# The first graph layer computed in one pass over tiles of 42 nodes x 3 relations, and the sort of the second layer shared otherwise between two engines

## What was changed

Layer 0 becomes one stage. Node tiles have 42 nodes instead of 128, and a one-hot matrix has 42 x 3 = 126 columns, a node and a relation each. There are 480 slots in 12 chunks of 40 (5 groups of 8); GpSimd gathers 59 groups, the last with one slot, into a ring of nine group buffers. A chunk's scores go through the scans at once with all three relations on the partitions (120), and its rows are summed while the next chunk is gathered. The sums stand in SBUF (`acc`) and are merged into tiles of 128 nodes at the end. The spill, `l0_softmax` and `sum_stage` are gone. The masks of the scans (`first_slots`, `first_chains`, `later_slots`) are now computed at the start of `l0_edges`. `rank` stays in `l0_edges` in another form. All 400 columns of the sort are done in layer 1's `gather_sum`, eight a group; ScalarE makes the long operand of six of them, VectorE that of two. The search for the slots' tiles at the very start is done otherwise too (an indirect DMA of 128 rows in place of a count over 24 borders). The core of the diff:

```diff
-KL0, KL1 = 3, 6
+KL1, KA1 = 8, 6
 VW = D + H
 WIN = 9
+TB = P // NREL
+Q0 = TB * NREL
+T0 = -(-N // TB)
+RB0, NB0 = 40, 12
+RW0 = RB0 * NREL
+NS0 = RB0 * NB0
+assert NS0 >= ET + T0 - 1
+GC0 = RB0 // G
+LW0 = 2 * H
+RWD = D + LW0 + 1
+AW = D + NREL * H
...
+                if k >= KA1:
+                    ins = v.tensor_scalar(t[0:EP, LW:LN], iota_ns[0:EP, :], phi[:, e:e + 1], None, ALU.is_equal)
...
-            for k, e in enumerate(cols):
+            for k, e in enumerate(cols[0:KA1]):
...
-        COLS0 = {n: range((n - RANK0) * KL0, (n - RANK0 + 1) * KL0) for n in range(RANK0, NG)}
+        COLS1 = {n: range(n * KL1, min((n + 1) * KL1, EC)) for n in range(-(-EC // KL1))}
...
-                        sp.dma_start(spill[:, n * G * P:(n + 1) * G * P].rearrange("p (k d) -> p k d", k=G),
-                                     rows_b[n % 4][:, :, 0:D]).then_inc(s_sp[n % 4], 16)
...
-        l0_softmax()
-        sum_stage("m0", WT, CSf, XC, l0_combine, combine_sp=l0_combine_sp)
...
+        NG0 = -(-(ET + T0 - 1) // G)
+        LAST0 = ET + T0 - 1 - (NG0 - 1) * G
+        NR0 = 9
+        ring = A1[:, 0:NR0 * G * RWD].rearrange("p (s w) -> p s w", w=RWD)
+        ring_b = [ring[:, G * k:G * (k + 1), :] for k in range(NR0)]
...
+                    for n in range(NG0):
+                        if n >= NR0:
+                            g.wait_ge(s_sum, n - NR0 + 1)
+                        for k in range(G if n < NG0 - 1 else LAST0):
+                            s = n * G + k
+                            g.indirect_dma_start(out=ring_b[n % NR0][:, k, 0:WA0], out_offset=None, in_=tab0,
+                                                 in_offset=bass.IndirectOffsetOnAxis(ap=i0[:, s:s + 1], axis=0)
+                                                 ).then_inc(s_rows[n % NR0], 16)
...
+                    def sums(m):
+                        pe.load(sum_regs, offI0[0:1, m * G:(m + 1) * G])
+                        offs = [pe.snap(r, min_val=0, max_val=1024 + 2 * RWD) for r in sum_regs]
+                        sw = SUMW[m % 2]
+                        if m >= 2:
+                            pe.wait_ge(s_fl, m - 1)
+                        for b in range(3):
+                            pe.matmul(sw[:, b, 0:3 * RWD], zeros[:, 0:Q0 // 2].bitcast(BF16), zeros[:, 0:206].bitcast(BF16)[:, 0:3 * RWD],
+                                      start=True, stop=False, skip_group_check=True)
+                        pe.wait_ge(s_oh, m + 1)
+                        pe.wait_ge(s_wt, m + 1)
+                        flat = sw.rearrange("p a n -> p (a n)")
+                        for k in range(G):
+                            last = pe.matmul(flat[:, ds(offs[k], RWD)], oh_b[m % 2][:, k * Q0:(k + 1) * Q0],
+                                             ring_b[m % NR0][:, k, :], start=False, stop=False, skip_group_check=True)
+                        last.then_inc(s_sum, 1)
...
+                    for T in range(NT):
+                        use = parts_of(T)
+                        pe.wait_ge(s_U, 1 + sum(use[-1] >= b for _, b in PIECES[:-1]))
+                        if T == 24:
+                            pe.wait_ge(s_ev, 1)
+                        out = ps[:, T // 3 % 8, T % 3 * AW:(T % 3 + 1) * AW]
+                        for t in use:
+                            o = P - (TB * t - P * T)
+                            ins = pe.matmul(out, pick[0:Q0, o:o + P], acc_t[:, t, :], start=t == use[0], stop=t == use[-1])
+                        if T % 3 == 2 or T == NT - 1:
...
+                    def scores(n):
+                        c, j = n // GC0, n % GC0
+                        v.wait_ge(s_look, n + 1)
+                        v.wait_ge(s_rows[n % NR0], 16 * (G * (n // NR0 + 1) if n < NG0 - 1 else G * (n // NR0) + LAST0))
+                        look, e = LOOK, E_b[c % 2][:, j * G:(j + 1) * G, :]
+                        v.tensor_copy(e[:, :, H:2 * H], look[:, :, 0:H])
+                        v.tensor_tensor(TS, look[:, :, H:2 * H], ring_b[n % NR0][:, :, D:D + H], ALU.add).then_inc(s_use, 1)
+                        v.wait_ge(s_use, n + 1)
+                        do(v.scalar_tensor_tensor(e[:, :, 0:H], TS, 0.2, TS, ALU.mult, ALU.max))
+                        do(v.tensor_tensor(XS[:, :, j * G:(j + 1) * G, :], bc(e[:, :, 0:H].unsqueeze(1), [P, NREL, G, H]),
+                                           bc(e[:, :, H:2 * H].unsqueeze(1), [P, NREL, G, H]), ALU.max))
+
+                    def weigh(m):
+                        rows = ring_b[m % NR0]
+                        vq = rows[:, :, 0:D].rearrange("p k (h c) -> p k h c", c=C)
+                        v.wait_ge(s_wc, m + 1)
+                        v.tensor_tensor(vq, vq, bc(rows[:, :, D:D + H].unsqueeze(3), [P, G, H, C]), ALU.mult).then_inc(s_wt, 1)
+
+                    def flush(m, at):
+                        v.wait_ge(s_sum, m + 1)
+                        sums = SUMW[m % 2][:, :, 0:3 * RWD].rearrange("p a (t w) -> p a t w", t=3)
+                        to = acc[:, ds(at, WIN * AW)].rearrange("p (a t w) -> p a t w", a=3, t=3)[:, :, :, 0:RWD]
+                        v.tensor_tensor(to, to, sums, ALU.add).then_inc(s_fl, 1)
+                        v.wait_ge(s_fl, m + 1)
+
+                    def scan(c, back):
+                        src, dst = (Y0, M0) if back else (X0, Y0)
+                        pen = (pen0_b if back else pen0_f)[:, c]
+                        st = -1 if back else 1
+                        e = P - 1 if back else 0
+
+                        def runs():
+                            for h in range(H):
+                                ins = v.tensor_tensor_scan(dst[:, h, ::st], pen[:, ::st], src[:, h, ::st], -BIG, ALU.add, ALU.max)
+                            do(ins)
+
+                        cols = slice(c * RB0, (c + 1) * RB0)
+                        runs()
+                        vp.give(v.nop())
+                        pv.take(v)
+                        for r in range(NREL):
+                            got = ps[0:H, SCR, r * RB0:(r + 1) * RB0]
+                            if back:
+                                ins = v.tensor_tensor_scan(CCb[:, r, 0:RB0][:, ::-1], pch0_b[:, cols][:, ::-1], got[:, ::-1], -BIG,
+                                                           ALU.add, ALU.max)
+                            else:
+                                ins = v.tensor_tensor_scan(CCf[:, r, 1:RB0 + 1], pch0_f[:, cols], got, CCf[:, r, 0:1], ALU.add, ALU.max)
+                        do(ins)
+                        CC, pca = (CCb[:, :, 1:RB0 + 1], pca0_b) if back else (CCf[:, :, 0:RB0], pca0_f)
+                        do(v.tensor_tensor(CR, CC, bc(pca[:, cols].unsqueeze(1), [H, NREL, RB0]), ALU.add))
+                        vp.give(v.nop())
+                        if not back:
+                            do(v.tensor_copy(CCf[:, :, 0:1], CCf[:, :, RB0:RB0 + 1]))
+                        pv.take(v)
+                        CI = (CIb if back else CIf)[0:RW0]
+                        do(v.tensor_copy(CI, ps[0:RW0, SCR, 0:H]))
+                        do(v.tensor_tensor(src[:, :, e], src[:, :, e], CI, ALU.max))
+                        runs()
+
+                    def weights(c):
+                        vp.give(v.nop())
+                        typ = bc(tpen[:, c].unsqueeze(1), [RW0, H, P])
+                        pv.take(v)
+                        do(v.tensor_tensor(X0, ps[0:RW0, SCR, :].rearrange("p (h e) -> p h e", h=H), typ, ALU.add))
+                        scan(c, False)
+                        scan(c, True)
+                        do(v.tensor_tensor(X0, M0, typ, ALU.add))
+                        vp.give(v.nop())
+                        do(v.tensor_tensor(DIF[0:RW0], CIf[0:RW0], M0[:, :, 0], ALU.subtract))
+                        do(v.tensor_scalar(DIF[0:RW0], DIF[0:RW0], 0.0, None, ALU.min))
+                        if c:
+                            do(v.tensor_scalar(ROW, iota_row[0:RW0, 0:Q0], SEAM[0:RW0, c:c + 1], None, ALU.is_equal))
+                        pv.take(v)
+                        do(v.tensor_reduce(MC, ps[:, SCR, 0:H * RW0].rearrange("p (h r s) -> p s h r", h=H, r=NREL), AX, ALU.max))
+                        e = E_b[c % 2].rearrange("p s (k h) -> p s k h", k=2)
+                        v.tensor_tensor(e, e, bc(MC.unsqueeze(2), [P, RB0, 2, H]), ALU.subtract).then_inc(s_x1, 1)
+                        v.wait_ge(s_e1, 2 * c + 1)
+                        if c:
+                            do(v.tensor_scalar(DIF[0:RW0], DIF[0:RW0], -1.0, None, ALU.add))
+                            vp.give(v.nop())
+                            pv.take(v)
+                            do(v.tensor_scalar(FAC[0:Q0], ps[0:Q0, SCR, 480:480 + H], 1.0, None, ALU.add))
+                            v.load(cross_reg, baseI0[0:1, 64 + c:65 + c])
+                            t0 = v.snap(cross_reg, min_val=0, max_val=(T0 - 1) * AW)
+                            part_ = acc[:, ds(t0, AW)]
```

(180 more changed lines are left out.)

1143 lines of the change are left out of this document (475 added, 668 removed).

## The program it belongs to

```python
def layer0(x, W, att_src, att_dst, bias, rel_w, edge_index, edge_type):
    self_idx = jnp.arange(N)
    src = concatenate([edge_index[0], self_idx])
    dst = concatenate([edge_index[1], self_idx])
    weights = softmax(rel_w)
    for r in range(3):
        h = (x @ W[r]).reshape(N, 4, 32)
        a_s = einsum('nhc,hc->nh', h, att_src[r])
        a_d = einsum('nhc,hc->nh', h, att_dst[r])
        score = leaky_relu(a_s[src] + a_d[dst], 0.2)
        mask = concatenate([edge_type == r, ones((N,), bool)])
        score = where(mask[:, None], score, -1e9)
        ex = exp(score - segment_max(score, dst)[dst])
        alpha = ex / segment_sum(ex, dst)[dst]
        out += weights[r] * (segment_sum(alpha[:, :, None] * h[src], dst) + bias[r])

def layer1(x, edge_index, edge_type, B, A, W0):      # 5 ratings
    out = x @ W0.T
    for r in range(5):
        out += segment_sum(where(edge_type == r, (x @ W[r].T)[src], 0), dst)

# layer 2: normalised sum over edges[0] = src (the other order), then @ weight.T, relu
# layer 3: two transformer convolutions
h = relu(layernorm(x)); x = x + layer0(h, ...)
h = relu(layernorm(x)); x = x + layer1(h, ...)
...
```

## Where the time went without the edit

| | before |
|---|---|
| median of 3 runs | 3659.82 us |
| profiled execution's own time | 3663.14 us |
| its span | 3661.3 us |
| GpSimd busy | 2151.2 us (59%) |
| VectorE busy | 1845.3 us (50%) |
| TensorE matmuls busy | 1765.9 us (48%) |
| ScalarE busy | 1313.9 us (36%) |
| mean granted TensorE clock | 0.681 |
| DMA | 325.04 MB, of it `q0` (indirect) 192.68 MB |

### Profiler output for the unedited kernel

One profiled execution on the slowest core, in us unless ns is written; L12 is line 12 of the kernel. 1 busy time (PEld: TensorE's weight loads), 2 busy tenths in 40 slices (PEclk: granted clock), 3 DMA queues, 4 the chain that ended last, 5 costly groups with the idle time before them and its releaser, 6 DMA issues. The chain is left out here.

```text
span 3661.3 us, 36088 instructions
## 1 busy us (share of the span) xinstructions
PE 1765.9 (48%) x9551; PEld 1462.5 (40%) x9552; DVE 1845.3 (50%) x4358; ACT 1313.9 (36%) x2392; POOL 2151.2 (59%) x2250
## 2 busy tenths in 40 slices
PE   2335555211772656565333333534566564456564
PEld 1334444111672444444233333334455443355463
DVE  7563223689676576666211111424555562445546
ACT  1003333110231666664100000135676552466665
POOL 0577777100560477777477777177777606777770
PEclk8555555555886887877556565756777786687777
DMA  1645545100452422222111111344444304444440
GB/s 46 151 126 135 127 126 128 32 0 0 138 150 70 130 53 53 53 53 53 50 53 52 53 53 52 59 135 127 127 130 125 100 21 144 124 131 124 127 120 18
DMA packets 220818, 325.04 MB, mean 89 GB/s; under 512 B 39468, under 2 KB 146213, under 8 KB 220655
## 3 DMA queue, kind: packets, MB, share of 16 engines
q0 software_dynamic: 80192, 192.68, 20.1%
q1 hardware_dynamic: 132975, 116.72, 11.1%
q10 hardware_dynamic: 7488, 13.63, 1.2%
HBM read 271.66 MB, written 52.02 MB: 88 GB/s over the span
## 5 line engine op out<-in xcount | busy, mean ns | idle before, releaser
L1520 POOL DMA_INDIRECT A<-tab,i x832 | 816.8, 982 | 444.7 <-issue 252.8
L1311 POOL DMA_INDIRECT A<-tab,A x832 | 790.9, 951 | 411.2 <-issue 253.0
L1344 PE MATMUL ps<-A 128*128 128x128 f32 x1664 | 365.0, 408 | 545.6 <-DMA A<-tab,A 541.3
L1344 PEld LDWEIGHTS ps<-A 128*128 128x128 f32 x1664 | 337.9, 310 | 581.1 <-issue 581.1
L661 POOL DMA_INDIRECT A<-tab,A x416 | 422.2, 1015 | 206.6 <-issue 126.5
L1653 DVE TENSOR_TENSOR A<-A,ps 128x1024 f32<-128x1024 f32 x104 | 127.0, 1221 | 507.0 <-DMA A<-tab,i 498.4
L1608 PE MATMUL ps<-A 128*128 128x132 f32 x1664 | 298.0, 351 | 124.6 <-ACT A L1557 102.4
L1590 PE MATMUL ps<-A 128*128 x1664 | 279.5, 338 | 154.6 <-ACT A L1540 153.9
L1608 PEld LDWEIGHTS ps<-A 128*128 128x128 f32 x1664 | 275.6, 255 | 167.7 <-issue 167.2
L1590 PEld LDWEIGHTS ps<-A 128*128 128x128 f32 x1664 | 267.0, 252 | 166.4 <-issue 164.7
L1366 DVE TENSOR_SCALAR A<-iota_row,A 128x128 f32<-128x128 f32 x416 | 87.6, 298 | 434.9 <-PE ps L1344 421.7
(11 more groups left out here) (370 smaller groups left out, 3492.7 us busy)
## 6 DMA issues: line engine op xcount, KB each, us to landing
spill<-A SPq DMA_DIRECT2D x52, 512.0 KB, 3.4
A<-spill SPq DMA_DIRECT2D x52, 512.0 KB, 4.2
A<-dl_dram SPq DMA_DIRECT2D x104, 256.0 KB, 3.5
A<-tab,A POOLq DMA_INDIRECT x1248, 2.5
A<-dl_dram ACTq DMA_DIRECT2D x52, 256.0 KB, 3.5
A<-tab,i POOLq DMA_INDIRECT x832, 2.8
A<-tab SPq DMA_DIRECT2D x3, 1600.0 KB, 13.0
tab<-A SPq DMA_DIRECT2D x5, 768.0 KB, 8.0
```

What stands on the lines that cost most here:

```text
L1311: g.indirect_dma_start(out=rows_b[n % 4][:, k, :], out_offset=None, in_=table, in_offset=bass.IndirectOffsetOnAxis(ap=idx[:, s:s + 1], axis=0)
L1344: last = pe.matmul(psf[:, ds(tiles[k], P)], oh_b[n % 2][:, k * P:(k + 1) * P], rows_b[n % 4][:, k, :], start=False, stop=False, skip_group ...
L1520: g.indirect_dma_start(out=rows_b[n % NROW][:, k, :], out_offset=None, in_=tab3, in_offset=bass.IndirectOffsetOnAxis(ap=i3[:, s:s + 1], ax ...
```

## A guess before measuring

VectorE and TensorE were to pace the fused first aggregation: 104 + 95 + 660 + 50, less 25, gives 885 us instead of 1161, 275 us gone; the second aggregation adds 8. Predicted 3,393 us, range 3,330 to 3,465.

## Measured

| | before | after |
|---|---|---|
| median of 4 runs | 3659.22 us | 3352.02 us (3349.73 to 3352.57) |
| profiled execution's own time | 3663.14 us | 3352.57 us |
| its span | 3661.3 us | 3350.4 us |
| GpSimd busy | 2151.2 us (59%) | 2103.6 us (63%) |
| VectorE busy | 1845.3 us (50%) | 1853.3 us (55%) |

The four runs before are the three given above and one more; the four runs after lie within 2.8 us.

A forecast was written before the change was run, and what follows sets the result against it.

The forecast's parts named there:

- GpSimd gathered nothing for nearly 500 us: First edge aggregation, before: from about 663 us GpSimd gathers nothing during softmax and spilled-row sum; the change removes both later stretches.
- the number of gathers: Fused first aggregation: 391 edge tiles plus 74 node-tile borders make 465 gathers, against 416 before.
- their price: Fused first aggregation: each gather at 0.97 us plus 0.30 us of issue, about 590 us in all.
- VectorE and TensorE set the pace "by a little": Fused first aggregation: five groups make 55 us a chunk against GpSimd's 51, so VectorE and TensorE set the pace.
- the pace of a chunk: Fused first aggregation: 55 us a chunk from five groups at 7 us and weights at 20 us; twelve chunks 660 us.
- 95 (until the first weights): Start of the first aggregation: about 95 us of preparation before the first chunk's weights are under way.
- 50 (the rest): End of the first aggregation: 50 us for the final tile merge.
- five groups at 7 us: Each fused chunk: a group's time between look-ups, about 7.1 us in the last aggregation, taken as 7 us.
- The 25 us taken off for the first chunk's overlap: First aggregation's sum: 25 us subtracted because the first chunk overlaps with GpSimd's lead.
- The node stage: Before the first aggregation: the node stage should end 10 us sooner.
- The second layer was to lose 8 us: Second aggregation: VectorE gets eight columns a group for six and two slot compares; some slack, 8 us added.
- The strongest rival: Chunk chains run serially at 90 us, second aggregation falls 60 us behind its gathers: about 3,670 us; slower given 0.03.

## Afterwards

### Why the prediction was right, and 41 us too long

**The main cause.** Layer 0 used to work in series: 548.8 us of gathers, then 498.2 us of softmax and sum without a gather. The fused stage does the weights and sums of one chunk while the next ones are gathered; gathers and chunks together take 629.9 us and only 104.1 us are left behind the last gather. That gives 315.5 us at the start of layer 1, and the whole kernel went from 3659.2 to 3352.0 us. That it is the overlap was shown on the chip: with six group buffers in place of nine, the same work and the same 465 gathers took 3591.6 us, so 240 of the 307 us are gone when GpSimd can run ahead by one group only of the chunk whose weights are being worked out. Less work is not the reason: VectorE's in layer 0 fell from 600 to 556 us, TensorE's matmuls from 450 to 413 us, and one after the other the new gathers (613 us) and twelve chunks of 49.4 us would, by my estimate from these figures, take some 1,200 us, more than the 1,047 of before. The sort's part of the change, put into the kernel before by itself, gained 5 us.

**Right: GpSimd gathered nothing for nearly 500 us, and that was the prize.** The prediction read from the gap between the last gather of layer 0 and the start of layer 1 that about 500 us held no gather; the windows give 498.2 us.

**Right: the number of gathers. Too low: their price.** Tiles of 42 nodes need 465 gathers instead of 416, as foretold. The prediction put them at 0.97 + 0.30 us, 590 us in all, though the 416 of before stood in its rows at 1.015 us. They cost 1.016 us each, though the spill's traffic is gone (325 to 280 MB), and 613 us in all. On such transfers the Trainium skill (page "DMA: Bandwidth & Descriptors", section "Latency and other measured facts") has a first-byte latency of about 1 us for DMAs issued by GpSimd, and lays it to the descriptor work of GpSimd's own cores. That is not the same quantity: the 1.016 us are the time for which a gather occupies GpSimd, and no run here shows the first byte.

**Half right: VectorE and TensorE set the pace "by a little".** The prediction put the chain at 55 us a chunk and the gathers at 51. The two are as close as that, but in the other order. On the chip the chain alone takes 49.4 us on the mean (measured with six of eight gathers, which gained only 11.3 us) and 40 gathers take 52.8 us, while GpSimd has a head start of 87 us from the preparation. The chain sets the pace as long as that lead lasts: GpSimd waited for a buffer twice, 16.7 us in all, the last time at 281 us. Behind that the gathers run without a stop and VectorE waits for rows, nine times, 21.5 us in all. The chain ends behind the gathers all the same: the last weights begin 14 us behind the last gather. Taking 153 us off the gathers gained 11 us, taking the backward scan off the chain gained 23 us, and both together gained 75 us, twice the sum: neither limit alone holds the stage. Running every scan twice, 12 x 5.5 = 66 us of work more, cost 47 us.

**The step that was mis-sized: the pace of a chunk.** The sum was 104 (start) + 95 (until the first weights) + 12 x 55 + 50 (the rest) - 25 = 885 us for the end of layer 0. Measured: 111.6 + 86.7 + 557.0 (11 chunks of 50.6) + 33.8 (last weights and the sums behind them, to 789.0 us) + 56.6 = 845.6 us, rounded. The 12 chunks were put at 660 us and took 591. The weights were nearly right, 18.2 us for 20. But "five groups at 7 us" was borrowed from layer 3, and there another engine sets the pace. In the very group that the prediction read (2524.8 to 2531.9 us) TensorE was busy throughout, at a granted clock of 0.60; but in the 7.0 us behind it TensorE was busy 4.9 us only and waited 2.0 us for ScalarE. ScalarE's share of a group follows without a gap in layer 3, and comes round every 6.8 us; in the fused stage it comes round every 5.7 us, mostly as it no longer copies rows (L1563, 1.04 us):

```profile
2524.65 1.15 ACT L1540 ACTIVATE A<-A,ones 128x1024 f32<-128x1024 bf16 x1
...
2531.45 1.15 ACT L1540 ACTIVATE A<-A,ones 128x1024 f32<-128x1024 bf16 x1
```

```profile
369.32 2.41 ACT L780 ACTIVATE A<-iota,A 128x126 f16<-128x126 f16 x8
...
375.02 2.41 ACT L780 ACTIVATE A<-iota,A 128x126 f16<-128x126 f16 x8
```

The groups of the fused stage go faster than that, 4.1 us each, at TensorE's own pace: it is busy all 4.14 us, at a granted clock of 1.00. Part of what ScalarE makes for them must be ready when they start; I infer this from the two paces, no run takes it away. That a look-up delivers 8 columns and not 128 does little for TensorE: 16 matmuls take 1.85 us here and 1.95 us in layer 3. The first group behind the weights, at a clock of 0.50, takes 8.1 us, so the low clock costs 4 us in this chunk. On the other side the ranking for the sort, which the sum left out, adds 6.4 us to the chunks that hold it (51.2 us against 44.7). The 25 us taken off for the first chunk's overlap had no ground, and hid part of the error; without them the prediction would have been 66 us too long.

**Smaller terms.** The node stage ends 2.5 us sooner, not 10. The second layer was to lose 8 us to the sort's larger share; from its start to its closing square root it took 596.2 us for 593.3, 2.9 us more. VectorE's slack there was real, and was used: its wait for sums fell from 149.6 to 79.9 us, with GpSimd waiting for no buffer in either. The rows, before and then after:

```profile
DVE A L1366 <- PE ps L1348: 149.6, 44, 7.6
```

```profile
DVE A L1402 <- PE ps L1384: 79.9, 35, 5.7
```

**The strongest rival** was that a chunk's chain would run serially at 90 us and layer 1 fall behind by 60 us. With nine buffers neither came. With six, the chunk took 72.7 us: the ring's depth is what stood between the forecast and a good part of that rival.

### What to carry to other kernels

- A stage of gathers with little other work is room for the work that follows it: look for a long stretch in which the engine that issues transfers is idle, and ask whether its work can be cut into chunks. Count buffers by the longest stop of the consumer: here, with 18 us of weights and five groups of 10.5 us a chunk, nine buffers were nearly enough (16.7 us of waiting), and six gave back 240 of 307 us. Numbers between were not tried.
- When two chains share a ring, sums of small waits on both sides do not say which one sets the pace. GpSimd waited 16.7 us of 630, and yet 25% fewer gathers gained 11 us only. Look first at when the waits fall: here GpSimd's came before 281 us and VectorE's after 347 us. Shorten each side alone and then both: if both together gain more than the sum, the two are balanced, and the next improvement has to shorten both.
- A pace borrowed from another stage should be taken apart first: which engine sets it there, and whether that engine has the same work in the new stage. Here it was ScalarE with 6.8 us a group in layer 3, and TensorE with 4.1 us in the fused stage.

### What the runs showed of the hardware

- Cutting a scan by head costs little: one scan of 104 x 512 took 1.22 us in layer 3, four of 120 x 128 take 1.37 us together. A plain tensor-tensor operation of 104 x 512 took 0.69 us. The Trainium skill (page "DVE: opcode table, instruction layouts, handler registers and perf-mode slots", section "Datapath and trigger behaviour") says that the scan's program runs at half throughput; 1.22 against 0.69 us, a factor of 1.8, is near that.
- The granted TensorE clock was 0.50 (1.2 GHz) over all 548.8 us of the gathers before, with TensorE's matmuls busy 47% of it, and 0.66 on the mean in the fused stretch, busy 57%. In the chunk from 350.9 us the clock was 0.56 over 18.2 us of weights, with TensorE busy 3.85 us, 0.50 in the first group behind them and 1.00 in the next: the same work took 8.1 and 4.1 us.
